# An expert stage of 23 tiles: written-out tiles in place of a loop of two

## What was changed

Two loops are replaced by Python loops, which write every tile out when the kernel is built. The tile index is then a constant in every wait and in every address that was worked out from it. The expert's number is still read from `tile_expert` into a register, and the weights are still loaded from an address that depends on it. The order of the instructions of each engine, the buffers and the waits stay.

```diff
         def tiles(eng, step):
 
-            each(eng, NT - NT % 2, 2, step)
-            if NT % 2:
-                step(NT - 1, 0)
+            for i in range(NT):
+                step(i, i % 2)
...
             load1(3, 1)
             step(3, 1)
-            with sp.Fori(2, NT // 2) as j:
-                for p in range(2):
-                    step(2 * j + p, p)
-            for i in range(NT - NT % 2, NT + 3):
+            for i in range(4, NT + 3):
                 step(i, i % 2)
```

## What the kernel has to compute

```python
logits = x @ Wg + bg
w, idx = jax.lax.top_k(logits, K)          # K = 2 of E = 8
w = jax.nn.softmax(w, axis=-1)
h = silu(einsum('bsh,ehf->ebsf', x, W1) + b1[:, None, None, :])   # 256 -> 1024
y = einsum('ebsf,efh->ebsh', h, W2) + b2[:, None, None, :]        # 1024 -> 256
comb = einsum('bske,bsk->ebs', one_hot(idx, E), w)
return einsum('ebsh,ebs->bsh', y, comb)
```

## Baseline

| | |
|---|---|
| time, median of 3 | 2090.11 us |
| profiled execution, time and span | 2090.4 us, 2088.7 us |
| TensorE matmul, busy | 1746.5 us (84%) |
| VectorE, busy | 1377.7 us (66%) |
| ScalarE, busy | 1163.7 us (56%) |
| GpSimd, busy | 640.2 us (31%) |
| mean granted TensorE clock | 0.900 |
| instruction queues q8 and q14, whole span | 93 packets, 1.52 MB; 53 packets, 0.43 MB |

### One profiled run, no edit

One profiled execution on the slowest core, in us unless ns is written; L12 is line 12 of the kernel. 1 busy time (PEld: TensorE's weight loads), 2 busy tenths in 40 slices (PEclk: granted clock), 3 DMA queues, 4 the chain that ended last, 5 costly groups with the idle time before them and its releaser, 6 DMA issues. The chain is left out here.

```text
span 2088.7 us, 43741 instructions
## 1 busy us (share of the span) xinstructions
PE 1746.5 (84%) x15589; PEld 1110.4 (53%) x15589; DVE 1377.7 (66%) x2686; ACT 1163.7 (56%) x2157; POOL 640.2 (31%) x631
## 2 busy tenths in 40 slices
PE   5499974488888748868499999999999976699996
PEld 4246652267777514724146666666566654355554
DVE  5545555267777697557477777777777644688886
ACT  3386642156655452044268888888888851343332
POOL 0036640500000240032246666666666630000000
PEclk7599985599999988969789999999999977799998
DMA  9030000556666220033711120110110000000001
GB/s 362 5 116 1 1 2 8 189 170 205 208 211 210 65 66 5 7 72 80 243 43 35 53 72 14 42 43 2 42 42 2 2 1 0 1 0 0 0 0 41
DMA packets 89346, 139.08 MB, mean 67 GB/s; under 512 B 18600, under 2 KB 70896, under 8 KB 85744
## 3 DMA queue, kind: packets, MB, share of 16 engines
q1 hardware_dynamic: 83920, 116.09, 17.1%
q10 hardware_dynamic: 2208, 12.63, 2.2%
q0 software_dynamic: 3072, 8.39, 1.2%
HBM read 101.77 MB, written 30.98 MB: 64 GB/s over the span
## 5 line engine op out<-in xcount | busy, mean ns | idle before, releaser
L1894 POOL TENSOR_TENSOR att_p_lo<-att_prob,att_p_hi 128x512 f16<-128x512 f32 x342 | 394.5, 1155 | 269.0 <-ACT att_p_hi L1870 257.8
L1908 DVE TENSOR_REDUCE att_part<-att_probe 128x1 f32<-128x512 f32 x488 | 336.9, 691 | 173.2 <-PE att_probe L1804 173.2
L1869 ACT ACTIVATE att_prob<-att_score 128x512 f32<-128x512 f32 x342 | 204.7, 598 | 65.6 <-PE att_score L1796 26.3
L1823 PE MATMUL att_out<-a1m_v,att_p_hi 128*128 128x65 f16 x2048 | 238.6, 192 | 0.6 <-POOL att_p_lo L1894 0.6
L1825 PE MATMUL att_out<-a1m_v,att_p_lo 128*128 128x65 f16 x2048 | 238.0, 194 | 0.0
L1824 PE MATMUL att_out<-a1m_v,att_p_hi 128*128 128x64 f16 x2048 | 236.6, 191 | 0.0
L1823 PEld LDWEIGHTS att_out<-a1m_v,att_p_hi 128*128 128x128 f16 x2048 | 192.0, 97 | 61.9 <-POOL att_p_lo L1894 0.9
L1824 PEld LDWEIGHTS att_out<-a1m_v,att_p_hi 128*128 128x128 f16 x2048 | 190.0, 97 | 57.1
L1870 ACT ACTIVATE att_p_hi<-att_score 128x512 f16<-128x512 f32 x342 | 203.0, 594 | 0.0
L1794 PE MATMUL att_score<-a1m_qk 97*128 97x512 f16 x512 | 195.6, 382 | 4.6 <-DMA a1m_qk<-att_rows 4.6
L1795 PE MATMUL att_score<-a1m_qk 96*128 96x512 f16 x512 | 195.0, 381 | 0.0
(11 more groups left out here) (459 smaller groups left out, 4553.3 us busy)
## 6 DMA issues: line engine op xcount, KB each, us to landing
e_raw<-in_L_ffn_W SPq DMA_DIRECT2D x46, 1024.0 KB, 5.9
adj_raw<-in_adj SPq DMA_DIRECT2D x16, 1024.0 KB, 6.6
a1m_qk<-qk_dram ACTq DMA_DIRECT2D x12, 768.0 KB, 7.1
qk_dram<-a1h_part SPq DMA_DIRECT2D x24, 256.0 KB, 3.9
h_slots<-cos_zeros SPq DMA_DIRECT2D x23, 256.0 KB, 3.2
e_rows<-h_slots SPq DMA_DIRECT2D x23, 256.0 KB, 5.0
y_slots<-e_y SPq DMA_DIRECT2D x23, 256.0 KB, 2.2
v_dram<-l_raw SPq DMA_DIRECT2D x6, 520.0 KB, 4.9
```

The source lines that it names most:

```text
L1823: pe.matmul(sums, lhsT=hi, rhs=v_hi_one, start=c == 0 and q == 0, stop=False, skip_group_check=True)
L1869: act.activation(prob[i % PB][:, :], bank[:, :], ACT.Exp).then_inc(prob_done, 1)
L1894: pool.tensor_tensor(p_lo[m % NB][:, :], prob[i % PB][:, :], p_hi[m % NB][:, :], ALU.subtract).then_inc(pool_low, 1)
L1908: dve.tensor_reduce(part[r // T % 2][:, r % T // G, r % G:r % G + 1], bank[:, :], AXF, ALU.max).then_inc(reduced, 1)
```

## Timing with the edit

About level: a run takes 0.16% less time than it did.

The written-out kernel takes 2085.36 us (median of 20 runs, 2082.63 to 2091.95) against 2089.39 us for the kernel before, timed beside it (20 runs, 2084.81 to 2091.15). The ratio is 0.9984, with a 95% interval of 0.9977 to 0.9990: 4.0 us less by the medians, 2.1 to 4.8 us (0.0010 and 0.0023 of 2089.39) by the interval. Two executions of one kernel lie up to 9 us apart, so the profiled span (2088.7 us before, 2081.9 us after) isn't used for the sum; the steps inside the stage are.

A forecast was written before the change was run, and what follows sets the result against it. The expert stage was taken as bound by a ring of engines, none busy throughout; 20 x 0.19 = 3.8 to 20 x 0.25 = 5.0 us saved, taken as 4.6 from about 2090, gave 2085.5 us, range 2082.5 to 2089.0.

The forecast's parts named there:

- the shorter ring: Expert stage, 410 to 710 us: each 12.71 us ring turn shortens by 0.19 to 0.25 us in twenty tiles.
- Register arithmetic behind the wait that ends last: Between waits in the expert stage's loop: this arithmetic goes, so a step takes 12.52 us, 0.19 less.
- The same on TensorE: From VectorE's end to TensorE's start: 0.06 us in the written-out tile, 0.15 us in the loop.
- 0.03 us more per tile from ScalarE's split of the down weights: ScalarE's split of the down weights in the ring: may give another 0.03 us per tile, an estimate.
- The row transfer can cut the gain: TensorE's turn of the next rows waits 1.32 us for them in one tile, ending near the up projection's start.
- SyncE's quicker issue would bring it earlier: On SyncE: its register work goes too, so the row transfer was expected earlier; no size given.
- Code fetch as the way to a slower kernel: Twenty more tiles of TensorE instructions fetched during weight loads: 2105 us if each held TensorE 1 us; chance of slower 0.11.

## Afterwards

### Why the prediction was right, and where its steps missed

The main cause is the shorter ring. A tile of the expert stage is a ring of three engines: VectorE ends the split of the up weights, TensorE projects up, ScalarE squashes the result, and VectorE goes on from there. The step from one tile to the next fell from 12.72 and 12.75 us to 12.51 us in the 20 tiles that left the loop: 10 x 0.21 + 10 x 0.24 = 4.5 us. Late rows took some of it back: two steps after were 0.77 and 0.48 us longer behind them and one before was 0.49 us longer, which leaves 3.7 us, and the stage of the profiled executions was 3.69 us shorter. The time fell by 4.0 us, from 2089.39 to 2085.36 us, where 2085.5 us was forecast. With the row transfers issued early in both kernels, so that nothing else disturbs the ring, loop and written-out form took 2088.85 and 2083.83 us.

- **Register arithmetic behind the wait that ends last.** The forecast put the whole loss down to this. It held on ScalarE. In the first tile of each pass of the loop, two register instructions of 35 and 37 ns ran between the end of the up projection and the activation; in the second, one of 35 ns and a wait instruction of 17 ns. With the loop kept and only the order of the waits turned, so that they run earlier, the step was 12.58 to 12.59 us; with ScalarE alone written out it was 12.58 to 12.60 us, the same. This is 0.14 to 0.16 us of the 0.21 to 0.24. The Trainium skill's page "Perfetto Trace Analysis" (sections "Sequencer-only Instruction (DRAIN, etc)" and "DVE / Act Engine Instruction (TENSOR_ADD, Activation, etc)") has the order behind it: an instruction that the sequencer handles itself waits in the sequencer, while an engine's instruction is pushed into a wait queue and the sequencer goes on. The trace agrees in that the register instruction started only once the up projection had ended, at 542.0 us, and the activation at 542.12 us.
- **The same on TensorE.** The size held: 0.13 to 0.15 us from the split to the matmul in the loop, 0.06 written out, and steps of 12.64 to 12.67 us with TensorE alone written out. The cause as put was too narrow. In the loop a register instruction of 46 or 32 ns ran between the two. With the waits turned, no register arithmetic was left there, but a wait instruction of 51 ns stood in its place, and the matmul still started 0.15 us late. So a wait instruction behind the last event cost as much here as register arithmetic did.
- **0.03 us more per tile from ScalarE's split of the down weights.** This estimate, which no row gave, missed. From the first activation to that split it is 2.35 us in the loop (554.84 to 557.19 us) and 2.34 written out (616.99 to 619.33 us), and from there to VectorE's split 1.97 us in both (to 559.16 and 621.30 us). What came in its place is that every second step of the loop was 12.75 us; the forecast had read the shorter one only, 12.71 us. The longer step is no cost of the loop's branch: it goes with instructions of the sequencer behind the last event that are 20 ns longer on ScalarE and 14 ns longer on TensorE in the first tile of a pass, and with the waits turned and the loop kept the steps were 12.58 and 12.59 us. That the two are of like size, so that 4.6 us stood for 4.5, is luck.
- **The row transfer can cut the gain, but SyncE's quicker issue would bring it earlier.** The first half held: late rows lengthened two steps of the profiled execution by 0.77 and 0.48 us. The second missed. The rows are issued sooner after the result of an earlier tile is ready (1.60 us after it, 443.70 to 445.30 us, in place of 2.08 us, 455.13 to 457.21 us), but they take 5.8 us to land in place of 5.0. With SyncE alone written out they took 5.6 us, and the time did not move (ratio 0.9998).
- **Code fetch as the way to a slower kernel.** It did not happen: the stage fetched 15 more packets of instructions on the queue q8, which has 18 in place of 4 with TensorE alone written out, and 6 more on q14, and the steps beside the two with late rows stayed within 12.50 to 12.52 us. The Trainium skill's page "Runtime: NRT & Kernel Launch" (section "Instruction fetch mechanics") says that a sequencer fetches the next block of 16 KiB while it runs the current one, at a cost that is mostly hidden; the trace agrees on q8, with 0.31 - 0.07 = 0.24 MB more in 15 packets, 16 KB each, and no step that is longer for them.

What stays open is why the kernels with one engine written out, or with the waits turned, met later rows than either whole form. TensorE alone written out took 4.2 us more than the kernel before, with steps of up to 15.73 us behind late rows; with SyncE alone one step took 14.83 us. Each was profiled once. VectorE alone was not written out; the 0.08 us with TensorE alone and the 0.14 us with ScalarE alone leave 0.02 us at most of the 0.21 to 0.24 us for it.

### What to carry to other kernels

In a loop whose tiles form a ring between engines, look at the gap between the event that ends last and the instruction that it releases: a written-out tile of the same kernel, first or last, shows what the gap could be, and the difference times the tiles is an estimate of the gain (4.5 us by the steps here, 4.0 measured). Part of it can be had without writing the loop out, by putting the wait that ends last behind the register arithmetic of the others, so long as the instruction itself carries that wait. A shorter ring leaves less slack to a transfer issued inside it, so look at which load lands just in time, and try to issue it earlier in the same stroke. Here that took every disturbed step of the loop tiles away, but a gain in time from it was not shown: the ratio to the kernel before was 0.9979 (0.9970 to 0.9987) with the rows early and 0.9984 (0.9977 to 0.9990) without.

### What the runs showed of the hardware that was not expected

- From the issue of a transfer of 256 KB behind a weight load of 1 MB to its first use on TensorE it was 4.7 to 6.5 us in most loop tiles. In one or two of the first loop tiles it was 6.7 to 7.6 us in each of the four kernels with one engine written out or the waits turned, with the same order of issue, and in two tiles of the form written out as a whole 7.1 and 6.8 us.
- With ScalarE alone written out, a wait of 3.15 us for rows cost 15.92 - 12.59 = 3.33 us of the step, and the next step was 13.51 us. A wait of 1.32 us for rows in the loop cost nothing, so the ring has slack for part of such a wait; here TensorE's granted clock was 0.64 and then 0.50 behind it, and its up projection ran at that half speed.
- The branch of the loop of two tiles shows no cost. With all loops kept and only the order of waits turned, the steps were 12.58 and 12.59 us, and the 0.07 to 0.08 us over the written-out 12.51 us is in TensorE's hand-over, 0.15 us in place of 0.06.
